# Softmax maxima per chunk inside the first edge pass, pieces of a node joined in the output stage

### Which function is being tuned?

```
k = mlp_k([h[src], edge_feat]);  v = mlp_v([h[src], edge_feat]);  q = mlp_q(h)
logits = sum(q[dst] * k, axis=-1) / sqrt(HEAD)          # per edge and head
mx  = segment_max(logits, dst)                          # per node and head
ex  = exp(logits - mx[dst])
den = segment_sum(ex, dst)
out = segment_sum(ex / den[dst] * v, dst)
out = mlp_o([out, h]) + h
```

### Which lines change?

`segment_exp` is gone. The k pass takes the logits in groups of eight chunks (128 rows of head and chunk, 125 edges): ScalarE copies a group, TensorE transposes it, VectorE runs two scans of 125 elements (forward, then backward over the result) whose flags start anew at each new node and at each chunk, TensorE transposes the maxima back, VectorE subtracts, ScalarE takes the exponential and the high half, VectorE the low half. The loop body grows from four to eight chunks (`UN`), while the buffers stay four deep (`RB`). The flags are made once, on VectorE, at the fifth step of the pass, from ten loads of `dst` that stand ahead of the first chunk's load on the same queue.

```diff
+                    at_group(j, u, 0, 2, piece_max)
+                    at_group(j, u, 3, 2, piece_subtract)
+                    at_group(j, u, 6, 2, piece_low)        # VectorE
+                    at_group(j, u, 6, 1, piece_in)
+                    at_group(j, u, 4, 2, piece_exp)        # ScalarE
+                    at_group(j, u, 7, 1, flip_logits)
+                    at_group(j, u, 2, 2, flip_back)        # TensorE
...
+                def piece_max(g, rows):
+                    dve.wait_ge(f["piece_lt"], g + 1)
+                    dve.tensor_tensor_scan(fwd[0:rows, :], flags(fl, g, rows), lt_ps[0:rows, 0:P], -BIG, ALU.add, ALU.max)\
+                       .then_inc(f["piece_fwd"], 1)
...
+                    dve.tensor_tensor_scan(mx[0:rows, ::-1], flags(bl, g, rows), fwd[0:rows, ::-1], -BIG, ALU.add, ALU.max)\
+                       .then_inc(f["piece_max"], 1)
+                    dve.wait_ge(f["piece_max"], g + 1)
+                    dve.tensor_copy(ends(g, rows), mx[0:rows, 0:P:P - 1]).then_inc(f["piece_kept"], 1)
...
+                def piece_exp(g, rows):
+                    cs = piece_columns(g, rows)
+                    act.wait_ge(f["piece_sub"], g + 1)
+                    act.activation(env.L[:, cs], env.L[:, cs], ACT.Exp).then_inc(f["piece_exp"], 1)
+                    act.wait_ge(f["piece_exp"], g + 1)
+                    act.activation(env.LP[:, 0, cs], env.L[:, cs], ACT.Copy, scale=UP).then_inc(f["piece_hi"], 1)
```

```diff
+                    for i in range(GC):
+                        n_g = len(range(i, CH, GC))
+                        sp.dma_start(pk[:, :].rearrange("h (c s) -> h c s", s=2)[:, i:CH:GC, :], peaks[i * NH:(i + 1) * NH, 0:n_g, :])\
+                          .then_inc(f["ends"], 16)
...
+                    for i, e in enumerate((0, P - 1)):
+                        sp.dma_start(sq_i[:, :].rearrange("h (c s) -> h c s", s=2)[:, :, i], by_chunk[:, :, e].to_broadcast([NH, CH]))\
+                          .then_inc(f["ends"], 16)
...
-                              (A[:, :, :], agg[0:N, :].rearrange("(t p) d -> p t d", p=P))):
+                              *((A[p0:p1, :, :], agg[0:N, :].rearrange("(t p) d -> p t d", p=P)[p0:p1, :, :]) for p0, p1 in SPLIT)):
...
+                pe.wait_ge(f["peak"], 2)
+                for n in range(4):
+                    last = pe.transpose(px[0][0:CR, n * NH:(n + 1) * NH], by_piece[:, n % 2, n // 2, :], env.ident[0:NH, 0:NH])
+                last.then_inc(f["weight_ps"], 1)
+                pe.wait_ge(f["weight"], 1)
+                pe.wait_ge(f["head"], T + 1)
+                for t in range(T):
+                    for h in range(2):
+                        last = pe.matmul(px[1][0:P, t * NH:(t + 1) * NH], OT[:, t, h, :], W4[:, 2 + h, :], start=(h == 0), stop=(h == 1))
+                last.then_inc(f["factor_ps"], 1)
+                pe.wait_ge(f["scaled"], 4)
+                pe.wait_ge(f["factor"], 1)
                 for t in range(T):
                     for h in range(2):
                         last = pe.matmul(pa[0][0:P, t * NH:(t + 1) * NH], OH[:, t, h, :], H[:, h, D:QW], start=(h == 0), stop=(h == 1))
```

More of the change, by code:

```diff
@@ L1356 @@
 LATE = 5
-UN = 4
-J0, J1 = 3, 42
+UN = 8
+RB = 4
+J0, J1 = 2, 21
+GC = 8
+NG = (CH + GC - 1) // GC
 def at(j, u, d):
@@ L1375, in chunks, with edge_pass @@
         step(*divmod(c, UN))
-def edge_pass(env, mode, edge_attr, tab, dst, agg, ahead=None):
+def edge_pass(env, mode, edge_attr, tab, dst, agg, peaks, ahead=None):
     env.stage += 1
@@ L1391, in edge_pass, with piece_columns, at_group @@
     W1, W2, G, BE = env.W1E[mode], env.W2E[mode], env.G[mode], env.BE[mode]
+    def piece_columns(g, rows):
+        return slice(g * 128, g * 128 + rows) if isinstance(g, int) else bass.ds(g * 128, rows)
+    def at_group(j, u, when, back, act_on):
+        if V or u != when:
+            return
+        g = j - back
+        if not isinstance(g, int):
+            act_on(g, 128)
+        elif 0 <= g < NG:
+            act_on(g, NH * min(GC, CH - GC * g))
     def loaded(j, u, both=True):
         return 16 * (j + 1 + (uses[u] * ci if both else 0))
+    LAST = CH + 6 if V else UN * (NG + 1) + 6
     with ExitStack() as ctx:
         sb = lambda n, sh, d=F32: env.sb(ctx, n, sh, d)
-        ef = sb("ef", [EF, UN, 128])
+        ef = sb("ef", [EF, RB, 128])
         efT = sb("efT", [128, 2, 2, P], F16)
-        hg = sb("hg", [P, UN, D])
+        hg = sb("hg", [P, RB, D])
         hs = sb("ehs", [P, 2, D])
@@ L1405, in edge_pass @@
         xh = sb("exh", [P, 2, D])
-        r32 = sb("er32", [128, UN, KC * P])
-        rT = sb("erT", [128, UN, 2, KC * P], F16)
+        r32 = sb("er32", [128, RB, KC * P])
+        rT = sb("erT", [128, RB, 2, KC * P], F16)
         if V:
@@ L1423, in _ @@
             def _(sp):
+                if not V:
+                    whole_groups = dst[0:CH // GC * GC * P].rearrange("(g i e) -> i g e", i=GC, e=P)
+                    for i in range(GC):
+                        sp.dma_start(seg[i * NH:(i + 1) * NH, 0:CH // GC, :],
+                                     whole_groups[i:i + 1, :, :].to_broadcast([NH, CH // GC, P])).then_inc(f["piece_rows"], 16)
+                    for i in range(CH % GC):
+                        at0 = (CH // GC * GC + i) * P
+                        sp.dma_start(seg[i * NH:(i + 1) * NH, CH // GC, :], bcast(dst[at0:at0 + P], NH, P)).then_inc(f["piece_rows"], 16)
                 for c in range(CH + LATE):
+                    if V and c == 8:
+                        for rows, gs in ((128, slice(0, NG - 1)), (NH * (CH % GC), slice(NG - 1, NG))):
+                            sp.dma_start(peaks[0:rows, gs, :], env.ends[0:rows, gs, :]).then_inc(f["ends_stored"], 16)
                     if ahead and c % 16 == 8:
@@ L1428, in _ @@
                     if c < CH:
-                        if c >= UN:
-                            sp.wait_ge(f["efT_lo"], b + c - UN + 1)
-                        sp.dma_start(ef[:, c % UN, :], edge_attr[c, :, :]).then_inc(ef_in[c % UN], 16)
+                        if c >= RB:
+                            sp.wait_ge(f["efT_lo"], b + c - RB + 1)
+                        sp.dma_start(ef[:, c % RB, :], edge_attr[c, :, :]).then_inc(ef_in[c % UN], 16)
                     x = c - LATE
+                    if V and c == CH:
+                        sp.wait_ge(f["ends_stored"], 32)
                     if V and x >= 0:
-                        if x >= UN:
-                            sp.wait_ge(f["sz"], x - UN + 1)
-                        sp.dma_start(dr[:, x % UN, :], bcast(dst[sl(x)], P, P)).then_inc(d_in[x % UN], 16)
+                        if x >= RB:
+                            sp.wait_ge(f["sz"], x - RB + 1)
+                        sp.dma_start(dr[:, x % RB, :], bcast(dst[sl(x)], P, P)).then_inc(d_in[x % UN], 16)
             @block.gpsimd
@@ L1517, in logits, with piece_flags @@
                     dve.wait_ge(f["red"], c + 1)
-                    dve.tensor_tensor(env.L[:, bass.ds(c * NH, NH)], red[:, :], qg[:, u, D:QW], ALU.add).then_inc(f["logit"], 1)
+                    dve.tensor_tensor(env.L[:, bass.ds(c * NH, NH)], red[:, :], qg[:, u % RB, D:QW], ALU.add).then_inc(f["logit"], 1)
+                def piece_flags():
+                    dve.memset(fl[:, :, 0:1], 0.0).then_inc(f["piece_flags"], 1)
+                    dve.wait_ge(f["piece_rows"], 16 * (GC + CH % GC))
+                    parts = ((slice(0, 128), slice(0, NG - 1)), (slice(0, NH * (CH % GC)), slice(NG - 1, NG)))
+                    for r, gs in parts:
+                        dve.tensor_tensor(fl[r, gs, 1:P], seg[r, gs, 1:P], seg[r, gs, 0:P - 1], ALU.not_equal).then_inc(f["piece_flags"], 1)
+                    dve.wait_ge(f["piece_flags"], 3)
+                    for r, gs in parts:
+                        dve.tensor_scalar(bl[r, gs, 1:P], fl[r, gs, P - 1:0:-1], -BIG, None, ALU.mult).then_inc(f["piece_flags"], 1)
+                    dve.memset(bl[:, :, 0:1], 0.0).then_inc(f["piece_flags"], 1)
+                    dve.wait_ge(f["piece_flags"], 6)
+                    for r, gs in parts:
+                        dve.tensor_scalar(fl[r, gs, 1:P], fl[r, gs, 1:P], -BIG, None, ALU.mult).then_inc(f["piece_flags"], 1)
+                    dve.wait_ge(f["piece_flags"], 8)
@@ new lines, in flags, with ends, piece_subtract @@
+                def flags(of, g, rows):
+                    if isinstance(g, int):
+                        return of[0:rows, g, :]
+                    return of[0:rows, bass.ds(g, 1), :].rearrange("p o e -> p (o e)")
+                def ends(g, rows):
+                    if isinstance(g, int):
+                        return env.ends[0:rows, g, :]
+                    return env.ends[0:rows, bass.ds(g, 1), :].rearrange("p o e -> p (o e)")
+                def piece_subtract(g, rows):
+                    dve.wait_ge(f["piece_back"], g + 1)
+                    of = env.L[:, piece_columns(g, rows)]
```

(135 more changed lines are left out.)

173 lines of the change are left out of this document (32 added, 141 removed).

### What did one profiled run look like?

One profiled execution on the slowest core, in us unless ns is written; L12 is line 12 of the kernel. 1 busy time (PEld: TensorE's weight loads), 2 busy tenths in 40 slices (PEclk: granted clock), 3 DMA queues, 4 the chain that ended last, 5 costly groups with the idle time before them and its releaser, 6 DMA issues. The chain is left out here.

```text
span 2722.8 us, 39477 instructions
## 1 busy us (share of the span) xinstructions
PE 2478.7 (91%) x10692; PEld 1541.0 (57%) x10692; DVE 1863.3 (68%) x4304; ACT 1377.1 (51%) x3812; POOL 1106.8 (41%) x877
## 2 busy tenths in 40 slices
PE   5999899999799999999944999999999989959869
PEld 3564348644366666666623666666666646534453
DVE  5573744342589899898977999999999933323582
ACT  1110311101188888888834888888888820001310
POOL 6777310000066666666602666666666510000000
PEclk9998998899799999999966999999999999869888
DMA  7000122021165555555523454444444420020001
GB/s 235 2 2 2 47 52 73 0 86 36 51 162 161 160 161 160 161 160 160 155 39 87 113 111 100 96 96 95 96 96 96 86 63 1 1 75 1 0 1 38
DMA packets 270078, 225.75 MB, mean 83 GB/s; under 512 B 170161, under 2 KB 213935, under 8 KB 269924
## 3 DMA queue, kind: packets, MB, share of 16 engines
q0 software_dynamic: 157760, 135.99, 19.5%
q1 hardware_dynamic: 110181, 82.47, 12.7%
q10 hardware_dynamic: 2063, 6.40, 0.8%
HBM read 203.59 MB, written 62.09 MB: 98 GB/s over the span
## 5 line engine op out<-in xcount | busy, mean ns | idle before, releaser
L1660 PE MATMUL pey<-W2Ek,erT 128*125 128x512 f16 x2040 | 468.6, 379 | 0.0
L1660 PE MATMUL pey<-W2Ev,erT 128*125 128x512 f16 x2040 | 468.4, 379 | 0.0
L1446 POOL DMA_INDIRECT hg<-hidden_k,srci x170 | 221.6, 1304 | 438.4 <-POOLq L1258 384.6
L1660 PEld LDWEIGHTS pey<-W2Ek,erT 128*125 128x125 f16 x2040 | 272.9, 136 | 136.5 <-issue 0.4
L1660 PEld LDWEIGHTS pey<-W2Ev,erT 128*125 128x125 f16 x2040 | 272.3, 136 | 136.1 <-DVE erT L1486 0.2
L1446 POOL DMA_INDIRECT hg<-hidden_v,srci x170 | 207.9, 1223 | 320.5 <-DVE ehs L1475 224.7
L1475 DVE TENSOR_TENSOR ehs<-peh,hg 125x512 f32<-125x512 f32 x340 | 235.1, 692 | 100.5 <-PE peh L1642 87.3
L1589 ACT ACTIVATE esq<-ehs 125x512 f32<-125x512 f32 x340 | 214.2, 630 | 139.2 <-DVE ehs L1475 139.2
L1453 POOL DMA_INDIRECT eqg<-queries,dsti x170 | 206.0, 1212 | 148.3 <-DVE logits L1518 147.1
L1459 POOL DMA_INDIRECT aggregate<-etot,scati x170 | 231.3, 1361 | 69.4 <-issue 49.3
L1600 ACT ACTIVATE er<-pet,edge_bek,edge_gk 128x125 f32<-128x125 f32 x680 | 250.8, 447 | 0.6 <-PE pet L1650 0.6
(11 more groups left out here) (385 smaller groups left out, 4170.0 us busy)
## 6 DMA issues: line engine op xcount, KB each, us to landing
ef<-in_edge_attr SPq DMA_DIRECT2D x340, 64.0 KB, 4.6
edr<-in_dst SPq DMA_DIRECT2D x170, 61.0 KB
counts<-shared ACTq DMA_DIRECT2D x1, 3750.0 KB, 13.0
aggregate<-shared SPq DMA_DIRECT2D x1, 2937.0 KB, 21.0
shared<-counts SPq DMA_DIRECT2D x10, 273.4 KB
counts<-cnum,cidx POOLq DMA_INDIRECT x170, 2.6
hg<-hidden_k,srci POOLq DMA_INDIRECT x170, 5.6
eqg<-queries,dsti POOLq DMA_INDIRECT x170, 5.4
```

The costliest lines, as they stand in the source:

```text
L1446: g.indirect_dma_start(out=hg[:, u, :], out_offset=None, in_=tab[mode][:, :], in_offset=bass.IndirectOffsetOnAxis(ap=env.srci[:, c:c + 1], ...
L1660: last = pe.matmul(py[u % 2][0:P, :], rT[:, u, r, sl(k)], W2[:, w2, k, :], start=(k == 0 and r == w2), stop=(k == KC - 1 and r == 1))
```

### What were the times without the change?

| what | before |
|---|---|
| time, median of three | 2720.42 us |
| profiled execution | 2724.45 us, span 2722.8 us |
| PE busy | 2478.7 us (91%) |
| DVE busy | 1863.3 us (68%) |
| ACT busy | 1377.1 us (51%) |
| POOL busy | 1106.8 us (41%) |

### Did it help?

New time over old: 1.0034, so close to no change.

The changed kernel takes 2731.02 us (median, 2729.71 to 2731.94), the kernel before 2721.28 us beside it: a ratio of 1.0034, 95% interval 1.0024 to 1.0044. It is slower by about 9.7 us. The profiled execution of the changed kernel has a span of 2730.2 us, 7.4 us more than the 2722.8 us of before, whose profiled execution took 2724.45 us, about 3 us over the median.

A forecast was written before the change was run, and what follows sets the result against it. TensorE was taken to bound the k pass. Terms: -79 (stage removed) + 10 (start) + 6 (flags) + 24 (groups) + 7 (last chain) + 24 (output) = -8 us, giving 2712 us, range 2675 to 2762.

The forecast's parts named there:

- The flags: Start of the k pass: making them for 2625 elements in three passes stops VectorE while the pipeline fills, 6 us.
- 1.1 us a group, 24 us in 22: Every group of the k pass: added table loads, copies, scans and transposes nearly fill all three engines, costing this much.
- strongest way to the other side: k pass groups: ScalarE's lump stalls VectorE and TensorE beyond the slack, 2.6 us a group, 57 instead of 24; 2745 us.
- The start of the k pass: Before the first chunk: the load of dst now stands ahead of it, costing 10 us.
- The removed stage with the last group's chain: Between k and v passes: removing the stage saves about 79 us; the chain after the last chunk costs 7 us.
- The output stage: After the v pass: small loads, scans, comparisons and 8.6 us of small matmuls precede its first matmul, costing 24 us.

### Why was the prediction wrong?

It forecast 2712 us and faster; the kernel took 2731.02 us and is slower. Two terms of what came back were too small, together by 40 us. The others were too large, together by 25 us, and by this luck the sum was off by only 15 us of the span.

**The main cause is the switch of ScalarE's function tables in every group of eight chunks of the k pass.** The prediction counted both table loads (twice 1.283 us), found that ScalarE's work just fits the idle time of a group, and took "1.1 us a group, 24 us in 22" for all the work of a group. A group went from 29.34 to 32.29 us, 2.95 us longer, and chunks 8 to 169 together became 56.4 us longer. With the exponential replaced by a copy, and all other work left in, a group was 0.43 us longer than before and the kernel took 2682.21 us. With the exponential once at the end of the pass, and everything computed, it took 2681.74 us, 49 us under the changed kernel and 1.5% under the kernel before. With the exponential alone in the groups, without scans and transposes, a group was 1.94 us longer than before, and with the scans alone left out 1.95; so the other 1.0 us came with the scans.

**The step that failed is how idle time was counted.** ScalarE's idle time in a group was set against a group's added work, as if it could be saved up. The work itself was sized well: the added instructions of a group take 3.5 us on ScalarE, where 3.3 was forecast, and 1.6 us on VectorE, where 1.5 was. In the kernel before, ScalarE waited 41.8 us in 400 for VectorE's additions, in 109 pieces of at most 0.6 us, one a chunk. A load of 1.283 us with two small instructions behind it takes about 2 us out of one chunk (1008.12 to 1010.06 us in the trace). VectorE then waits up to 1.93 us for the copy of the next chunk's edge features, and in 400 us TensorE does 1914 matmuls in place of 2075. In the changed kernel ScalarE still waited 33.1 us of 400, so its time as a whole was not used up. The prediction did name a stall by this lump as its strongest way to the other side, 2.6 us a group and 57 us in all, but not as the likeliest case. That the measured 56.4 us lies so close to the 57 is partly luck, since a third of a group's 2.95 us came with the scans.

The Trainium skill, page "ScalarE: Activation LUTs", section "Table sets: the hidden batching unit", has the rule: if a kernel needs both exp and sqrt, do all the exps together, then all the sqrts. The trace agrees: a group took 32.29 us with the switches and 29.56 with the exponentials together.

**The start of the k pass** was forecast at 10 us and measured 18.0. The ten loads of dst stand ahead of the first chunk's load on the same queue. That load was issued at 748.63 us in place of 742.38, and ScalarE had it at 764.45 us in place of 744.20: of these 20 us, 6 are the issuing of the ten loads and 14 the landing behind them. With them spread behind the chunks' loads VectorE's first addition came back to within 0.8 us of the kernel before, and the kernel took 2717.73 us. The delay is not the same in every execution: in the traces of the other edited kernels with the ten loads in front, the first addition came 13.1 to 17.5 us later than before. The 10 us were sized from a wait of 13.3 us for a similar load in the removed stage, and part of it was taken off without a reason in the rows.

**The flags**, which tell the scans where a node begins, were forecast at 6 us and measured 4.9 among the first eight chunks: VectorE makes them in one go, from 780.46 to 787.08 us.

**The removed stage with the last group's chain** was forecast at -79 + 7 = -72 us; last chunk of k to first chunk of v measured -79.4. With the copies, transposes, scans and subtractions taken out of the groups it took 24.17 us from the last chunk of k to the first of v, in place of 28.58 with them and 107.97 in the kernel before. So this chain behind the last chunk costs about 4.4 us, where 7 were forecast, and the stage without it about 84 us, where 79 were.

**The output stage** was forecast at 24 us and measured 7.4. The small loads were waited for 11.6 us; the joining, the comparisons and most of the first 8.6 us of small matmuls then ran while the 1,250 sums were still being loaded, for which VectorE waited another 6.8 us. The load of the sums was issued 9.3 us later than before, behind the small loads, but landed 21.9 us after its issue in place of 26.9, so it came only 4.4 us later. DMA busy tenths from 2385 to 2450 us in 40 slices, the kernel before:

```profile
DMA  0000123333333334383479995000000000000000
```

and the changed kernel:

```profile
DMA  0000033599379999999999969992000000000000
```

With one transfer to 125 partitions about 3 tenths of the 16 DMA engines are busy; with the split at partition 112 it is 9 tenths. The Trainium skill, page "DMA: Bandwidth & Descriptors", section "Why a DMA increments its semaphore by 16 and not by 1", says that a transfer uses the largest number of engines up to 16 that divides the slowest dimension of both its sides. An estimate by that rule gives 125 partitions 5 engines and 112 partitions 16, and the 3 and 9 tenths agree. How much of the small term is the split's was not run by itself.

By terms: forecast -72 + 10 + 6 + 24 + 24 = -8 us; measured, in the span, -79.4 + 18.0 + 4.9 + 56.4 + 7.4 + 0.1 in the v pass = +7.4 us.

### What carries over to other kernels?

In this software pipeline idle time came in pieces, one a step, and an added instruction had to fit the piece that it met. So compare its length with the longest single wait of its engine (here 1.283 us with 0.6), not with the sum of the waits over many steps. Work that needs another function table belongs where its switch happens once: moved behind the loop, the exponentials cost 3.6 us at the end of the pass in place of 2.7 us in every group of eight chunks. And look at what stands ahead of a pass's first load on its queue: here ten loads for the flags moved the whole pass by 13.1 to 18.0 us.

### What did the runs show of the hardware that was not expected?

- Effects of two engines did not add: the table loads, with the exponential and the halves of the weights, lengthened a group of eight chunks by 1.94 us, the group's work without the loads by 0.43, both by 2.95.
- A scan of 125 elements on 128 partitions took 0.404 and 0.418 us, one of 340 elements 0.853, and one of 4250 elements 9.0 us. At the rate of the longest, 125 elements would be 0.27 us and 340 elements 0.72, so about 0.14 us of each is not its elements.
- About 8,500 elements of 4 and 8 bytes (2,720 pairs of maxima, 5,440 and 339 elements of `dst`), in 13 loads, were waited for only 11.6 us.
